# Routing of a 32-expert stage in two parts: three token groups first, the last group behind them

### What is the reference?

```python
x2 = _layernorm(src, ln2_g, ln2_b)
sel = jax.nn.sigmoid(x2 @ sel_w)                  # 32 scores for each token
scores, idx = jax.lax.top_k(sel, K)               # K = 4
gate = (jax.nn.one_hot(idx, E, dtype=sel.dtype) * scores[..., None]).sum(-2)
h = jax.nn.relu(jnp.einsum('bsd,edh->bseh', x2, keys))
moe_out = jnp.einsum('bseh,ehd,bse->bsd', h, values, gate)
return src + moe_out
```

### What does the change do?

The routing of the 32-expert stage, before one pass over 16 tiles behind the logits of all four groups, becomes a function route_tiles that is called for tiles 0 to 11 (EARLY) and for tiles 12 to 15 (LATE). ScalarE's exponential is split in the same way; its first part stands between the last group's square root and the last group's scaling, and waits for the logits of three groups. The clears of the routing's tiles go behind the first group's step in VectorE's loop. TensorE transposes the gates of three groups behind the first part and those of the last group behind the second; they go to banks 3, 5, 1 and 2 instead of 0 to 3. ScalarE copies three of the banks out and VectorE the last one; before, each copied two. The order of the stores follows these signals; they still stand behind the meeting. The functions of the first expert stage lose only the branches for the 32-expert stage.

```diff
@@ -288,6 +288,9 @@
         TURN = [[0, 1], [4, 5]]
         FIRST = [2, 0, 4]
         MEETINGS = [3, 4, 9, 10]
+        GATE_BANK = [3, 5, 1, 2]
+        EARLY = (0, GT * (NG - 1))
+        LATE = (GT * (NG - 1), TT)
 
 
 
@@ -424,10 +427,10 @@
 
             def gates_out(k):
                 for g in range(NG):
-                    if k == 0 or g % 2:
-                        e.wait_ge(gt_ok_a, g + 1 if k == 0 else NG + g // 2 + 1)
+                    if k == 0 or g < NG - 1:
+                        e.wait_ge(gt_ok_a, NG * k + g + 1)
                     else:
-                        e.wait_ge(gt_ok, g // 2 + 1)
+                        e.wait_ge(gt_ok, 1)
                     e.dma_start(g_dram[:, g * GW:(g + 1) * GW], GTs[g]).then_inc(gt_out, 16)
                 e.wait_ge(gt_out, 16 * NG * (k + 1))
 
@@ -612,7 +615,9 @@
                 if f == 4:
                     e.wait_ge(gate_ok, 2)
                     for g in range(NG):
-                        gates(g, g)
+                        if g == NG - 1:
+                            e.wait_ge(gate_ok, 3)
+                        gates(g, GATE_BANK[g])
 
             def attention(a):
                 HB = NH * a
@@ -1059,17 +1064,18 @@
                     heads_in(g + 2)
                     if a2 is not None:
                         project(f, a2, g)
+                    if f == 4 and g == 0:
+                        route_clear()
+                        e.sem_inc(ex_in, 1)
                 if f == 1:
                     route_clear()
                 if f == 4:
-                    route_clear()
-                    route_logits(4)
-                    route_top(4)
-                    route_gates(4)
-                    for g in range(0, NG, 2):
-                        e.wait_ge(gtp_ok, NG + g + 1)
-                        e.tensor_copy(GTs[g], PS[0:NE1, g, :]).then_inc(gt_ok, 1)
-                    e.wait_ge(gt_ok, 2)
+                    for n, tiles in enumerate((EARLY, LATE)):
+                        e.wait_ge(ex_ok, 2 + n)
+                        route_tiles(*tiles)
+                    e.wait_ge(gtp_ok, NG + NG)
+                    e.tensor_copy(GTs[NG - 1], PS[0:NE1, GATE_BANK[NG - 1], :]).then_inc(gt_ok, 1)
+                    e.wait_ge(gt_ok, 1)
 
             def project(f, a2, g):
                 b, half = g // 2, g % 2
@@ -1131,14 +1137,29 @@
                 own(e.memset(gate[:], 0.0))
                 own.settle()
 
-            def route_logits(f):
-
-                m = f == 4
-                ne = NE1 if m else NE0 - 1
-                e.wait_ge(lgt_ok, NG * (1 + m))
-                if m:
-                    e.sem_inc(ex_in, 1)
-                    return
+            def route_tiles(lo, hi):
+
+                val = lg[:, lo:hi, 0:NE1]
+                own(e.tensor_scalar(val, val, 1.0, None, ALU.add))
+                own.settle()
+                own(e.reciprocal(val, val))
+                own.settle()
+                for t in range(lo, hi):
+                    own(e.max(m8[:, t, :], lg[:, t, 0:NE1 + 8]))
+                own.settle()
+                own(e.tensor_copy(rp[:, lo:hi, 0:4], m8[:, lo:hi, 0:4]))
+                own.settle()
+                for t in range(lo, hi):
+                    own(e.match_replace(lg2[:, t, 0:NE1 + 8], rp[:, t, :], lg[:, t, 0:NE1 + 8], 0.0))
+                own.settle()
+                own(e.tensor_tensor(gate[:, lo:hi, :], lg[:, lo:hi, 0:NE1], lg2[:, lo:hi, 0:NE1], ALU.subtract))
+                own.settle()
+                e.sem_inc(gate_ok, 1)
+
+            def route_logits():
+
+                ne = NE0 - 1
+                e.wait_ge(lgt_ok, NG)
                 ps = PS[:, 7, :].rearrange("p (t x) -> p t x", t=TT)[:, :, 0:ne]
                 own(e.tensor_tensor(lg2[:, :, 0:ne], ps, rows[:, 2, 0:ne].unsqueeze(1).broadcast_to([P, TT, ne]), ALU.add))
                 own.settle()
@@ -1146,46 +1167,38 @@
                 own.settle()
                 e.tensor_tensor(lg[:, :, 0:ne], lg2[:, :, 0:ne], each(sm[:, 0, :], ne), ALU.subtract).then_inc(ex_in, 1)
 
...
@@ -1403,12 +1416,23 @@
                                      PS[:, 5, :].rearrange("p (t h d) -> p t h d", t=GT, h=H), ACT.Copy)\
                             .then_inc(v_ok, 1)
 
+                def select_scores(n, tiles):
+
+                    lo, hi = tiles
+                    e.wait_ge(lgt_ok, NG + hi // GT)
+                    if n == 0:
+                        e.wait_ge(ex_in, 2)
+                    e.activation(lg[:, lo:hi, 0:NE1], PS[:, 7, lo * NE1:hi * NE1].rearrange("p (t x) -> p t x", x=NE1),
+                                 ACT.Exp, scale=-1.0).then_inc(ex_ok, 1)
+
                 for g in range(NG):
                     n = 2 if f in (2, 3) else 1
                     norms[0] += 1
                     e.wait_ge(var_ok, norms[0])
                     e.activation(sd[:, 0:n, :], sd[:, 0:n, :], ACT.Sqrt).then_inc(sd_ok, 1)
                     projected(g - 1)
+                    if f == 4 and g == NG - 1:
+                        select_scores(0, EARLY)
                     e.wait_ge(xT_ok, 4 * f + g + 1)
                     if f < 2:
                         e.activation(xT(f, g), bank(0), ACT.Copy).then_inc(xs_ok, 1)
@@ -1424,14 +1448,11 @@
                 projected(NG - 1)
 
                 if f == 4:
-                    e.wait_ge(ex_in, 2)
-                    e.activation(lg[:, :, 0:NE1], PS[:, 7, :].rearrange("p (t x) -> p t x", t=TT), ACT.Exp, scale=-1.0)\
-                        .then_inc(ex_ok, 1)
-                if f == 4:
-                    for g in range(1, NG, 2):
+                    select_scores(1, LATE)
+                    for g in range(NG - 1):
                         e.wait_ge(gtp_ok, NG + g + 1)
-                        e.activation(GTs[g], PS[0:NE1, g, :], ACT.Copy).then_inc(gt_ok_a, 1)
-                    e.wait_ge(gt_ok_a, NG + 2)
+                        e.activation(GTs[g], PS[0:NE1, GATE_BANK[g], :], ACT.Copy).then_inc(gt_ok_a, 1)
+                    e.wait_ge(gt_ok_a, NG + NG - 1)
 
             def stacks_stored(a):
```

More of the change, by code:

```diff
@@ L1147, in route_logits, with route_top @@
                 e.tensor_tensor(lg[:, :, 0:ne], lg2[:, :, 0:ne], each(sm[:, 0, :], ne), ALU.subtract).then_inc(ex_in, 1)
-            def route_top(f):
-                m = f == 4
-                ne = NE1 if m else NE0 - 1
+            def route_top():
+                ne = NE0 - 1
                 val = lg[:, :, 0:ne]
[L1154 to L1164, removed]
+                e.wait_ge(ex_ok, 1)
+                own(e.tensor_reduce(sm[:, 0, :], val, AX.X, ALU.add))
+                own.settle()
+                own(e.reciprocal(sm[:, 1, :], sm[:, 0, :]))
+                own.settle()
+                own(e.tensor_tensor(val, val, each(sm[:, 1, :], ne), ALU.mult))
                 own.settle()
@@ L1168, in route_top, with route_gates @@
                 own.settle()
-            def route_gates(f):
-                m = f == 4
-                ne, top = (NE1, 4) if m else (NE0 - 1, 2)
+            def route_gates():
+                ne, top = NE0 - 1, 2
                 own(e.tensor_copy(rp[:, :, 0:top], m8[:, :, 0:top]))
@@ L1178, in route_gates @@
                 own.settle()
-                g0 = gate[:, :, 0:ne] if m else gate[:, :, 1:ne + 1]
+                g0 = gate[:, :, 1:ne + 1]
                 own(e.tensor_tensor(g0, lg[:, :, 0:ne], lg2[:, :, 0:ne], ALU.subtract))
                 own.settle()
[L1182 to L1188, removed]
+                own(e.tensor_reduce(sm[:, 0, :], g0, AX.X, ALU.add))
+                own.settle()
+                own(e.reciprocal(sm[:, 1, :], sm[:, 0, :]))
+                own.settle()
+                own(e.tensor_tensor(g0, g0, each(sm[:, 1, :], ne), ALU.mult))
+                own.settle()
                 e.sem_inc(gate_ok, 1)
@@ L1251, in experts0 @@
             def experts0():
-                route_logits(1)
+                route_logits()
                 zero_acc()
@@ L1289, in experts0 @@
                 weights(0, 0)
-                route_top(1)
+                route_top()
                 products(0, 0, 0, False)
-                route_gates(1)
+                route_gates()
                 for tg in range(1, NG):
```

### What did one profiled run look like?

The page is one execution under the profiler, slowest core; times in us unless marked ns, Lnnn a source line. Parts: engine busy times, 40 slices in busy tenths (PEclk is TensorE's granted clock), DMA queues, the critical chain, the costliest instruction groups (busy, mean ns, idle before and its releaser), DMA issues.

```text
span 2063.2 us, 40377 instructions
## 1 busy us (share of the span) xinstructions
PE 1916.3 (93%) x13792; PEld 1158.3 (56%) x13792; DVE 1382.1 (67%) x1775; ACT 1204.8 (58%) x2287; POOL 507.4 (25%) x493
## 2 busy tenths in 40 slices
PE   5999999799995999999689999999999999977998
PEld 2333333577772333333456666666666666655887
DVE  6999998556658899996565555555555545346776
ACT  2699999466652799999224444444444444433553
POOL 2000000178872200000222222222222222003654
PEclk8799999799997799999799999999999999988999
DMA  8545452121106445453512111111221111014564
GB/s 270 139 120 136 122 135 78 60 88 63 51 0 186 124 119 134 122 137 84 175 53 59 52 50 47 48 47 47 51 62 50 50 47 48 8 33 178 215 219 143
DMA packets 90190, 198.58 MB, mean 96 GB/s; under 512 B 19873, under 2 KB 49313, under 8 KB 84769
## 3 DMA queue, kind: packets, MB, share of 16 engines
q1 hardware_dynamic: 90080, 197.10, 33.0%
HBM read 162.42 MB, written 36.18 MB: 96 GB/s over the span
## 4 chain that ended last, share of the span: by engine, by line
PE 47%; DVE 2%; DMA 1%; SPq 1%; issue 0%; ACT 0%; DVEq 0%; ACTq 0%
PE PS L744 17%; PE PS L828 8%; PE PS L756 6%; PE PS L730 6%; PE PS L739 4%; PE PS L719 4%; DVE M L1220 1%; DMA Ks<-in_kv 0%; SPq L366 0%; PE PS L542 0%; PE PS L763 0%; PE PS L572 0%; PE PS L702 0%; DMA k_stack<-PR_r 0%; PE PS L563 0%
## 5 line engine op out<-in xcount | busy, mean ns | idle before, releaser
L1199 DVE TENSOR_REDUCE M<-PS 128x1 f32<-128x1024 f32 x512 | 595.2, 1217 | 21.3 <-PE PS L625 15.7
L1465 ACT ACTIVATE PR<-PS 128x512 f32<-128x512 f32 x1024 | 539.1, 602 | 40.1 <-PE PS L640 19.2
L1501 ACT ACTIVATE PR<-PS 128x512 f32<-128x512 f32 x512 | 305.9, 598 | 377.9 <-PE PS L744 374.0
L1220 DVE TENSOR_REDUCE M<-PS 128x1 f32<-128x1024 f32 x256 | 311.8, 1221 | 218.5 <-PE PS L730 211.4
L650 PE MATMUL PS<-PR,Va 128*32 128x256 f32 x4096 | 331.2, 396 | 16.3 <-POOL Va L1648 3.2
L640 PE MATMUL PS<-Qs_r,Ks_r 32*128 32x512 f32 x1024 | 309.5, 506 | 0.5 <-ACT PR L1465 0.4
L625 PE MATMUL PS<-Ks_r,Qs_r 32*128 32x512 f32 x1024 | 268.9, 522 | 21.6 <-DVE M L1199 10.3
L625 PEld LDWEIGHTS PS<-Ks_r,Qs_r 32*128 32x128 f32 x1024 | 99.3, 191 | 226.5 <-issue 152.4
L1215 DVE TENSOR_TENSOR rt<-PS,rel 128x512 f32<-128x512 f32 x128 | 88.5, 691 | 160.6 <-PE PS L702 159.1
L650 PEld LDWEIGHTS PS<-PR,Va 128*32 128x32 f32 x4096 | 83.4, 108 | 150.1 <-issue 61.7
L744 PE MATMUL PS<-BIG_r,Eh 128*128 128x512 f32 x512 | 159.4, 393 | 0.0
(11 more groups left out here) (200 smaller groups left out, 3033.5 us busy)
## 6 DMA issues: line engine op xcount, KB each, us to landing
Qs_r<-q_stack SPq DMA_DIRECT2D x384, 128.0 KB, 2.6
Ks_r<-k_stack SPq DMA_DIRECT2D x384, 128.0 KB, 3.1
Qs<-g_dram SPq DMA_DIRECT2D x29, 1024.0 KB, 4.7
o_dram<-Ob SPq DMA_DIRECT2D x96, 128.0 KB, 2.0
Ks<-g_dram SPq DMA_DIRECT2D x10, 1024.0 KB, 4.8
q_stack<-hl_r SPq DMA_DIRECT2D x18, 256.0 KB, 3.1
k_stack<-hl_r SPq DMA_DIRECT2D x18, 256.0 KB, 4.0
q_stack<-PR_r SPq DMA_DIRECT2D x18, 256.0 KB, 3.1
```

What stands on the lines that cost most here:

```text
L1199: e.tensor_reduce(M[:, s, qt:qt + 1], PS[:, 2 + 2 * (qt % 2):4 + 2 * (qt % 2), :] .rearrange("p a b -> p (a b)"), AX.X, ALU.max, negate=Tr ...
L1220: e.tensor_reduce(M[:, s, qt:qt + 1], PS[:, bk:bk + 2, :].rearrange("p a b -> p (a b)"), AX.X, ALU.max, negate=True).then_inc(max_done, 1)
L1465: e.activation(PR[:, kt % 4, qh * GW:(qh + 1) * GW], bank(RING[(x + turn) % 3]), ACT.Exp, scale=SCALE).then_inc(exp_done, 1)
L1501: e.activation(PR[:, kt % 4, qh * GW:(qh + 1) * GW], bank(TURN[kt % 2][qh]), ACT.Exp)\
```

### How long did it take before?

| | before |
|---|---|
| median of 3 runs | 2068.61 us (2066.15 to 2069.77) |
| profiled execution, span | 2063.2 us |
| TensorE busy | 1916.3 us, 93% |
| VectorE busy | 1382.1 us, 67% |
| ScalarE busy | 1204.8 us, 58% |
| 1852 to 1866 us: TensorE busy, granted clock | 3.04 of 14.00 us, 0.50 |
| 1866 to 1870.4 us | 3.35 of 4.40 us, 0.63 |
| 1870.4 to 1880 us | 6.44 of 9.60 us, 1.00 |

### What did the forecast say?

The last row stage was taken as bound by a chain of small operations across engines, not TensorE. Routing about 3.5 us earlier plus about 2.2 for transposes and copies, 5.6 us in all, gave 2063.0 us, range 2060.3 to 2065.8.

### Faster or slower?

The edit hardly moved the run time (-0.35%).

| | before | after |
|---|---|---|
| median | 2069.24 us | 2062.49 us |
| ratio to before, 95% interval | | 0.9965 (0.995 to 0.9981) |
| profiled execution, span | 2063.2 us | 2060.5 us |
| last group's rows end, to the first gate store's issue | 18.17 us | 12.89 us |
| first gate store to the end of the span | 192.86 us | 192.97 us |

The kernel is faster: by 6.75 us as the difference of the medians, by about 7.2 us as the ratio has it, with an interval of about 3.9 to 10.3 us. The fourth row of the table is one stretch of the profiled execution.

A forecast was written before the change was run, and what follows sets the result against it.

The forecast's parts named there:

- What bounds the stage: Last row stage: a chain of small operations crossing engines, not TensorE; 3.31 us wait, 9.4 routing, sixteen transposes of 3.36.
- Routing done about 3.5 us earlier: VectorE's routing: twelve tiles from about 1852.6 take 7.2 us, the last four 2.95; ends near 1862.75 us.
- About 2.2 us for transposes and copies, hand-overs taken off: Behind the routing: one transpose group, 0.84, and one copy, 0.7, against 3.36 + 0.6; 0.2 us of hand-overs.
- Clears moved into VectorE's idle time, called free: VectorE's clears, about 1.3 us and ending at 1853.52, move into its earlier idle 1.91 us at no cost.
- The table load and the first exponential behind the last square root: ScalarE: the 1.28 us load and first exponential follow the last square root, so routing starts about 1852.6 instead of 1856.84.
- The strongest other way: Early exponential holds up ScalarE's last group, halves run in sequence, about 1 us added operations: 2069.6 us; no separate chance given.
- It reaches the end: Meeting of all engines, stores and row loads behind them move by the same 5.6 us; expert stage unchanged.

### Why was the prediction right?

The main cause of the outcome is shown: VectorE starts to route twelve of sixteen tiles while TensorE and ScalarE still make the last group's logits, and three quarters of the gate transposes run beside the routing of the other four tiles. From the end of the last group's rows to the first gate store (the stretch, below) it takes 12.89 us instead of 18.17, 5.28 us less, and all that follows takes the same 193 us. With VectorE alone put back to one pass, which takes both away, the stretch was 18.30 us and the kernel's time not told from before (ratio 0.9991, 0.9976 to 1.0006). With the routing in two parts but all transposes held back until both are done, it was 15.55 us: about half of the gain is the routing and half the transposes.

- **What bounds the stage.** The prediction said a chain of small operations, with a wait of 3.31 us, 9.4 us of routing and sixteen transposes behind it. Right: the kernel after shows the same kind of chain without the last group's scaling and logits in it, and VectorE's wait for the exponential down to 0.40 us.
- **Routing done about 3.5 us earlier.** It ended 10.96 us behind the last rows instead of 14.05: 3.1 us earlier. The start was right (0.41 us behind the rows, 0.43 forecast); twelve tiles took 7.3 us for 7.2, four tiles 3.1 for 2.95, with 0.15 for the hand-over between them, which the forecast did not count. Split in two, the routing takes 10.55 us instead of 9.4; 10.15 was forecast, and these 0.4 us are the term that was too small.
- **About 2.2 us for transposes and copies, hand-overs taken off.** From the end of the routing to the last copy it was 4.05 us and is 1.73 (forecast 0.84 + 0.7 + 0.2): 2.3 us. With all transposes held back the stretch was 2.66 us longer than after.
- **The store behind the last copy.** Not in the prediction: it follows by 0.20 us instead of 0.06. In all 3.1 + 2.3 - 0.1 = 5.3 us, where 5.6 was forecast.
- **Clears moved into VectorE's idle time, called free.** Right as to their cost: VectorE still waited 2.03 us for TensorE behind them. But the prediction gave the place no worth, and it has one. With the clears put back behind the loop the stretch was 15.89 us, 3.0 longer, since the early exponential waits for them, and its table load of 1.28 us then waits as well. Without the split the early clears and the early load brought nothing (18.30 against 18.17 us); without the early clears the split brought 2.3 us (15.89 against 18.17). Together they brought 5.3.
- **The table load and the first exponential behind the last square root.** Right: the load starts at 1853.23, 0.02 us behind it, and one load serves both exponentials, although the two scalings of the last group run between them. The Trainium skill, page "ScalarE: Activation LUTs", section "Table sets: the hidden batching unit", says that cheap functions such as copy and identity are in every set; the trace agrees, with no load between the exponentials at 1854.52 and 1858.63 and two scalings there.
- **The strongest other way**, that the early exponential holds up the last group on ScalarE and the two halves run one after the other, did not happen. The exponential came at 1854.52, and the last group's logits were made from 1856.68 on; its scaling was not held up, since ScalarE waited 0.84 us for TensorE ahead of it. With the clears put back behind the loop it was: the last group's transposes were done at 1851.07 and its scaling began at 1853.06, behind the early exponential. Even there the late exponential was done at 1856.12, 4.5 us before VectorE turned to the last four tiles.
- **It reaches the end.** From the first store to the end it took 192.86 us before, 192.97 after, and 192.92 in a second profile of after.

The forecast of 2063.0 us stands beside 2062.49. That closeness is in part luck: two comparisons with before gave 6.75 and 6.3 us by the medians, 7.2 (3.9 to 10.3) and 5.2 (1.0 to 9.5) by the ratios, and the stretch gives 5.3, which lies in both intervals. What the medians have beyond 5.3 us, no profile shows as the change's.

### What carries over to other kernels?

When one serial engine waits for the last of several groups and the work of each group is independent, route (or reduce) the groups that are there and let the last one follow; what it saves is read as the wait that vanishes, less the operations that are now done twice, plus what of the next engine's work comes to lie beside the second part. Such a split gives less when its first input comes late (2.3 us instead of 5.3 here, with the clears late): look for everything that the first part waits for, clears, signals and table loads among them, and move those too. When the gain is a few tenths of a per cent and executions of one kernel differ by more, measure the stretch between two events in the trace that enclose the change.

### What did the runs show of the hardware that was not expected?

- **A step's length follows TensorE's granted clock at the time.** In six profiles the step from the second group's rows to the third's, with the same matmuls, took 7.24, 7.21 and 7.47 us at mean clocks of 0.94, 0.94 and 0.91, and 8.61, 8.46 and 8.72 us at 0.70, a mixture of 1.2 and 2.4 GHz. In the step ahead of it TensorE had been busy 4.8 us of 6.8 or 6.9 in all six, at 0.56 to 0.60 where the next step was short and 0.50 to 0.54 where it was long: where it was short, the clock had risen a little sooner. Four of the six executions run one and the same program up to there, with 0.70, 0.70, 0.94 and 0.91. So 1.0 to 1.5 us of a profile's difference there is the clock's, not the change's. The Trainium skill, page "TensorE: Matmul & The Clock Gate", Part 1, says that the moment at which the clock changes varies from run to run of one kernel; these rows agree.
- **The same behind a pause.** In two of the four experiments (VectorE in one pass, and the clears put back behind the loop) the granted clock was 0.69 and 0.68 in the 10.4 us that begin 9.6 us behind the first store, after TensorE had waited 3.4 and 3.3 us for GpSimd, and what follows the store took 194.0 and 194.1 us instead of 192.9. After had 1.00 there behind a like wait of 3.3 us. With the transposes held back it was 0.74 in the 9.6 us right behind the store, where TensorE was busy 8.42 us for 6.44 in after, and waited 1.3 us for GpSimd instead of 3.3; what follows took 193.05 us. There the lower clock filled idle time.
- **The spread between two profiles of after lies ahead of the change.** The first table load of this stage came at 1825.62 us in one and at 1830.75 in the other, 5.13 us apart, when the spans were 4.7 us apart.
- **A table load can run ahead of its operation's wait, or behind it.** Before, the load started at 1854.84, while the exponential behind it had to wait until 1856.14 for the logits; with the clears put back behind the loop it started only at 1851.38, when the signal came that its exponential waits for. There a wait, ending at 1851.3, stood in ScalarE's queue as an instruction of its own. The load took 1.28 us each time, and the exponential followed within 0.1 us. The Trainium skill, page "ScalarE: Activation LUTs", section "What ACT_TABLE_LOAD costs", gives 1283 ns for the load, which agrees, and about 1380 ns more for a drain; no such time is seen in the kernel after, with 0.02 us from the square root's end to the load and 0.01 from the load's end to the exponential.
